# Two-layer decoder, attention core: products with the values split into two pieces between the phases of a head pair, context transposes split in two, first loads without their extra wait

### What is the reference?

```python
def _L1_xattn_ref(values, keys, query, mask, Wv, Wk, Wq, Wo, bo):
    N, S, E, H = (4, 256, 128, 16)
    D = E // H
    n, q_len = (query.shape[0], query.shape[1])
    v = (values @ Wv.T).reshape(n, -1, H, D)
    k = (keys @ Wk.T).reshape(n, -1, H, D)
    q = (query @ Wq.T).reshape(n, q_len, H, D)
    energy = jnp.einsum('nqhd,nkhd->nhqk', q, k)
    energy = jnp.where(mask == 0, jnp.float32(-1e+20), energy)
    attn = jax.nn.softmax(energy / np.sqrt(D), axis=3)
    out = jnp.einsum('nhqk,nkhd->nqhd', attn, v).reshape(n, q_len, E)
    return out @ Wo.T + bo
...
x = _layernorm(x + _L0_attn_ref(x, ...))             # rotary, no mask
x = _layernorm(x + _L0_xattn_ref(x, ctx_1024, ctx_1024))  # ALiBi, causal
x = _layernorm(x + _L0_ffn_ref(x, ...))              # 64 chosen tokens of 512: causal attention and FFN
x = _layernorm(x + _L1_attn_ref(x, ...))             # Gaussian bias
x = _layernorm(x + _L1_xattn_ref(ctx_1024, ctx_1024, x, mask, ...))
x = _layernorm(x + _L1_ffn_ref(x, ...))              # 8 experts, 2 per token
```

### What was edited?

Between the two phases of a pair, TensorE now issues half of a group's values (one tile of 128 keys, four heads) instead of the whole group after an odd pair. The group u // 2 - 1 gets its first half at even u and its second at u + 1; group 3 of the batch before gets its halves at u = 0 and 1. The four context transposes of 128 queries are issued as two and two, after pairs u % 4 = 2 and 3. The turn of maxima at u = 1 now precedes nothing but the next pair. In SyncE's queue the first loads of four cores no longer wait for the last scores of the core before; `load` itself still waits for the buffer's own last reader.

```diff
--- before.py
+++ after.py
@@ -447,7 +447,7 @@
             if be and a == 1:
                 st.then_inc(self.st_ready.sem, 1)
 
-        def heads(bm, be, u):
+        def begin(bm, be, u):
 
             if bm and u == 0:
                 pe.wait_ge(*self.feat[bm.buf].at(bm.feat))
@@ -455,8 +455,6 @@
                 if u % 4 == 0:
                     pe.wait_ge(*self.m_in[be.buf][u // 4].at((be.use + 1) * 32))
                 after(pe, self.exp_done, be.no * 8 + u - 1)
-            phase(bm, be, u, 0)
-            phase(bm, be, u, 1)
 
         def turn_m(b, half):
 
@@ -467,52 +465,56 @@
             last.then_inc(self.mt_ready.sem, 1)
             self.m_turned += 1
 
-        def values(b, grp):
-
-
-            if grp == 0:
-                pe.wait_ge(*self.va_ready.at(b.no + 1))
-            pe.wait_ge(*self.exp_done.at(b.no * 8 + 2 * grp + 2))
-            after(pe, self.ot_done, b.no * 4 + grp)
-            for kt in range(nqt):
-                lo, n = self.queries[kt]
-                for hh in range(4):
-                    last = nc.tensor.matmul(
-                        g.bank[6][PVW * hh:PVW * hh + PVW, lo:lo + n],
-                        g.VA[b.par][:, kt, 8 * (hh % 2) + 2 * grp + hh // 2, :],
-                        g.PT[grp % 2][:, hh, self.offset[kt]:self.offset[kt] + n],
-                        start=kt == 0, stop=kt == nqt - 1)
-            last.then_inc(self.pv_done.sem, 1)
-
-        def turn_context(b, qt):
-
-            after(pe, self.mts_done, self.m_turned)
-            after(pe, self.cx_done, self.turned)
-            pe.wait_ge(*self.ot_done.at(b.no * 4 + 4))
-            for grp in range(4):
+        def values(b, grp, kt):
+
+
+            if kt == 0:
+                if grp == 0:
+                    pe.wait_ge(*self.va_ready.at(b.no + 1))
+                pe.wait_ge(*self.exp_done.at(b.no * 8 + 2 * grp + 2))
+                after(pe, self.ot_done, b.no * 4 + grp)
+            lo, n = self.queries[kt]
+            for hh in range(4):
+                last = nc.tensor.matmul(
+                    g.bank[6][PVW * hh:PVW * hh + PVW, lo:lo + n],
+                    g.VA[b.par][:, kt, 8 * (hh % 2) + 2 * grp + hh // 2, :],
+                    g.PT[grp % 2][:, hh, self.offset[kt]:self.offset[kt] + n],
+                    start=kt == 0, stop=kt == nqt - 1)
+            if kt == nqt - 1:
+                last.then_inc(self.pv_done.sem, 1)
+
+        def turn_context(b, qt, half):
+
+            if half == 0:
+                after(pe, self.mts_done, self.m_turned)
+                after(pe, self.cx_done, self.turned)
+                pe.wait_ge(*self.ot_done.at(b.no * 4 + 4))
+            for grp in (2 * half, 2 * half + 1):
                 last = nc.tensor.transpose(g.bank[7][:, grp * P:(grp + 1) * P], g.OT[b.par][:, grp, qt * P:(qt + 1) * P],
                                            g.ident[:, :])
-            last.then_inc(self.cxt_ready.sem, 1)
-            self.turned += 1
+            if half == 1:
+                last.then_inc(self.cxt_ready.sem, 1)
+                self.turned += 1
 
         self.m_turned = self.turned = 0
 
         def step(j, bm, be, bc):
             for u in range(8):
-                heads(bm, be, u)
-                if u == 1:
-                    if be:
-                        after(pe, self.mts_done, self.m_turned)
-                        turn_m(be, 1)
-                    if bc:
-                        values(bc, 3)
-                elif u % 2 == 1 and be:
-                    values(be, u // 2 - 1)
+                begin(bm, be, u)
+                phase(bm, be, u, 0)
+                if be and u >= 2 and u % 2 < nqt:
+                    values(be, u // 2 - 1, u % 2)
+                if bc and u < nqt:
+                    values(bc, 3, u)
+                phase(bm, be, u, 1)
+                if be and u == 1:
+                    after(pe, self.mts_done, self.m_turned)
+                    turn_m(be, 1)
                 if bm and u == 5:
                     after(pe, self.mts_done, self.m_turned)
                     turn_m(bm, 0)
-                if bc and u % 4 == 3 and u // 4 < nqt:
-                    turn_context(bc, u // 4)
+                if bc and u % 4 >= 2 and u // 4 < nqt:
+                    turn_context(bc, u // 4, u % 2)
                 if self.tail and u % 2 == 1:
                     self.tail.run("tensor", pe, (j, u // 2))
 
@@ -1957,7 +1959,6 @@
             mask.sync(sp)
 
             def first_loads():
-                sp.wait_ge(*core_a0.st_ready.at(8 * B))
                 core_x0.first_loads(sp, (rows_q[1], rows_k[1]))
             split_x0_keys.wait_written(sp)
             split_x0.sync(sp, first_loads)
@@ -1966,7 +1967,6 @@
             split_x1_keys.sync(sp)
 
             def first_loads():
-                sp.wait_ge(*core_x0.st_ready.at(8 * B))
                 core_f0.first_loads(sp, rows_f)
             split_x1_keys.wait_written(sp)
             split_f0.sync(sp, first_loads)
@@ -1974,7 +1974,6 @@
             core_f0.sync(sp, rows_f)
 
             def first_loads():
-                sp.wait_ge(*core_f0.st_ready.at(8 * depths.NP))
                 core_a1.first_loads(sp, (rows_q[1], rows_k[1], rows_x), "qk")
             split_a1.sync(sp, first_loads)
             gauss.sync(sp, rows_x)
@@ -1984,7 +1983,6 @@
             core_a1.sync(sp, (rows_q[1], rows_k[1], rows_x))
 
             def first_loads():
-                sp.wait_ge(*core_a1.st_ready.at(8 * B))
                 core_x1.first_loads(sp, (rows_q[0], rows_k[2]))
             split_x1.sync(sp, first_loads)
             split_x1.wait_written(sp)
```

### Where does the old version spend its time?

The page is one execution under the profiler, slowest core; times in us unless marked ns, Lnnn a source line. Parts: engine busy times, 40 slices in busy tenths (PEclk is TensorE's granted clock), DMA queues, the critical chain, the costliest instruction groups (busy, mean ns, idle before and its releaser), DMA issues.

```text
span 1110.1 us, 20468 instructions
## 1 busy us (share of the span) xinstructions
PE 810.2 (73%) x7212; PEld 450.8 (41%) x7237; DVE 627.6 (57%) x1590; ACT 520.2 (47%) x867; POOL 182.6 (16%) x312
## 2 busy tenths in 40 slices
PE   6257777389997635966657777389999962999970
PEld 3013334224443322434413334213333442999970
DVE  3287774466764743426457775356666445555567
ACT  2237776525555321322717776405555532666630
POOL 3421110101110020000501110210000006403214
PEclk9659999569999775557959999759999985999995
DMA  5842204342101022000522210142120051212212
GB/s 155 230 134 69 58 9 156 102 104 60 56 7 73 14 72 70 6 1 1 164 65 65 65 34 2 52 103 63 31 59 2 2 228 48 72 48 67 66 39 71
DMA packets 75656, 75.56 MB, mean 68 GB/s; under 512 B 21472, under 2 KB 65248, under 8 KB 74800
## 3 DMA queue, kind: packets, MB, share of 16 engines
q1 hardware_dynamic: 72400, 64.10, 20.7%
q0 software_dynamic: 3168, 10.29, 2.7%
HBM read 50.66 MB, written 23.13 MB: 66 GB/s over the span
## 4 chain that ended last, share of the span: by engine, by line
PE 61%; DVE 14%; issue 7%; SPq 5%; DMA 5%; ACT 4%; POOL 4%; POOLq 0%; DVEq 0%; ACTq 0%
PE PS L413 13%; PE PS L429 12%; PE PS L480 12%; PE PS L1611 7%; DVE MS L574 7%; PE PS L493 4%; PE PS L1621 4%; SPq L666 3%; PE PS L420 2%; PE PS L173 1%; PE PS L827 1%; POOL experts_x L1522 1%; ACT X L858 1%; DMA rows_k<-parts 1%; POOL parts L300 1%
## 5 line engine op out<-in xcount | busy, mean ns | idle before, releaser
L574 DVE TENSOR_REDUCE MS<-PS 128x2 f32<-128x512 f32 (+2 forms) x576 | 341.0, 615 | 163.1 <-PE PS L429 101.9
L550 ACT ACTIVATE BIG<-PS 128x1024 f32<-128x1024 f32 (+2 forms) x288 | 260.1, 906 | 217.7 <-PE PS L429 156.9
L413 PE MATMUL PS<-BIG 62*128 62x256 bf16 (+1 forms) x1088 | 216.2, 287 | 132.2 <-DVE MS L574 56.8
L420 PE MATMUL PS<-BIG 64*128 64x256 bf16 (+1 forms) x1088 | 197.8, 273 | 0.9 <-issue 0.5
L413 PEld LDWEIGHTS PS<-BIG 62*128 62x128 bf16 x1088 | 70.3, 96 | 281.3 <-issue 189.3
L480 PE MATMUL PS<-BIG,VA 128*32 128x256 f32 (+1 forms) x2176 | 143.7, 377 | 3.4 <-ACT OT L529 3.4
L1611 PE MATMUL PS<-OT,VA 128*128 128x128 f32 x736 | 96.6, 279 | 0.4 <-ACT OT L1668 0.4
L1611 PEld LDWEIGHTS PS<-OT,VA 128*128 128x128 f32 x736 | 91.3, 195 | 0.6 <-ACT OT L1668 0.6
L480 PEld LDWEIGHTS PS<-BIG,VA 128*32 128x32 f32 x2176 | 62.2, 111 | 51.0 <-issue 30.2
L639 POOL CAST MB<-MS 128x16 bf16<-128x16 f32 (+1 forms) x72 | 14.2, 197 | 409.0 <-DVE MS L574 318.6
L589 DVE RECIPROCAL rsum<-PS 128x16 f32<-128x16 f32 x68 | 17.5, 257 | 109.9 <-PE PS L493 109.9
(11 more groups left out here) (218 smaller groups left out, 1092.7 us busy)
## 6 DMA issues: line engine op xcount, KB each, us to landing
rows_q<-parts SPq DMA_DIRECT2D x32, 192.0 KB, 2.4
rows_k<-parts SPq DMA_DIRECT2D x32, 192.0 KB, 2.1
BIG<-rows_q SPq DMA_DIRECT2D x64, 96.0 KB
BIG<-rows_k SPq DMA_DIRECT2D x64, 96.0 KB
BIG<-in_ex_w SPq DMA_DIRECT2D x3, 2048.0 KB, 12.0
BIG<-rows_q SPq DMA_DIRECT2D x64, 64.0 KB
BIG<-rows_k SPq DMA_DIRECT2D x64, 64.0 KB
OT<-experts_x SPq DMA_DIRECT2D x46, 64.0 KB, 1.8
```

The costliest lines, as they stand in the source:

```text
L413: return nc.tensor.matmul(g.bank[4 + a][:, first:first + kw], g.Q6[b.buf][rows, u, qt * P:(qt + 1) * P], g.K6[b.buf][rows, u, 0:kw], start ...
L420: return nc.tensor.matmul(g.bank[2 * (u % 2) + a][:, self.offset[kt]:self.offset[kt] + n], g.K6[b.buf][rows, u, kt * P:(kt + 1) * P], g.Q6 ...
L550: nc.scalar.activation(g.PT[grp % 2][:, 2 * (u % 2):2 * (u % 2) + 2, 0:self.width], g.bank2[u % 2][:, :, 0:self.width], ACT.Exp, scale=SCALE)\
L574: nc.vector.tensor_reduce(g.MS[:, 0:n, a, u], g.bank[4 + a][:, 0:n * w].rearrange("p (n k) -> p n k", n=n), axis=AX_X, op=ALU.max, negate= ...
```

### What were the times without the change?

| what | before |
|---|---|
| median of 3 runs | 1119.7 us (1118.48 to 1123.57) |
| profiled execution: its own time | 1111.88 us |
| profiled execution: its span | 1110.1 us |
| TensorE matmul busy | 810.2 us (73%) |
| VectorE busy | 627.6 us (57%) |
| ScalarE busy | 520.2 us (47%) |
| mean granted TensorE clock | 0.834 |
| reductions of maxima (L574), 576 | 341.0 us |
| exponentials (L550), 288 | 260.1 us |
| products with the values (L480), 2176 | 143.7 us |

### Did it help?

The edit cost 6.5% of the run time.

The kernel after takes 1193.47 us (median of 9 runs, 1189.57 to 1200.33), the kernel before 1120.16 us (10 runs): ratio 1.0655, interval [1.0629, 1.068]. The profiled execution after took 1190.49 us, its span is 1188.7 us. The same work is done (20464 instructions, 75.56 MB moved); TensorE is busy 71% of the span instead of 73%. The profiled execution before (1111.88 us) was shorter than any timed run of that kernel on record (at least 1114.74 us): the two profiles lie 78.6 us apart and the medians 73.3, so a stage's figure that is taken against that profile can be some microseconds too large.

What follows compares the result with a forecast made beforehand. The bound was TensorE's in-order queue: how soon each product with the values may start after its exponential. Losses of 24, 18, 15 and 0 us sum to 57, taken slightly lower, on 1120.16 us before: 1172 us, range 1140 to 1192.

Steps and rivals of the forecast that it cites:

- the masked cross attention: First half of values waits 0.6 to 1.0 us, four times per batch, with one phase to fill it: 24 us lost.
- the causal one: Causal attention: first halves wait 0.7 to 1.0 us each behind a phase of 0.59 us; net loss about 18 us.
- the two unbiased self-attentions: Waits of about 1.2 us replace VectorE's idle 0.65 us behind a block of values and exceed it: about 15 us lost.
- The deduction for overlap: Over the whole kernel: slightly less than the 57 us sum, since waits overlap the pieces moved; 5 us taken off.
- First loads: Loads at the start of cores: they follow earlier stages whose scores should long be done, so 0 us.
- The other side: Unbiased cores: exponentials and copies ready, split removes 0.65 us in 64 groups; 42 us faster, 1078 us; chance of faster 0.07.

### Why the prediction gave the right direction and too small a loss

**The main cause.** The first half of each group of values was moved to a place on TensorE's queue where its input isn't ready. It needs the exponential of the pair just before and a bank that ScalarE copies out only after that exponential; TensorE stops there 126 times for 92.4 us in all, where the kernel before waited 3.4 us for that copy. With the values alone put back to whole groups after the odd pair, and everything else of the change kept, the kernel took 1115.22 us instead of 1193.47: that place and the split cost 78.3 us, and the rest of the change gains some 5 us on the 1120.16 us of before. With the values split as in the change, but issued one pair later (and the context transposes whole), it took 1117.28 us and waited 5.1 us: it is the place that costs, and the splitting little beside it.

**What of the wait is what.** The prediction named two things that a first half waits for, the exponential (1.02 us of 128x1024, 0.81 us of 128x768) and the copy queued behind it (0.36 us, a little later still where the copy of the turned maxima stands between). With the copy moved ahead in ScalarE's order and TensorE's order untouched the kernel took 1140.66 us. So 52.8 us of the loss is the copy's place in ScalarE's queue, and the other 25.4 us, against the whole groups, are the exponential and the splitting; how much each of these two is was not separated. The Trainium skill, "TensorE: Matmul & The Clock Gate", the table at its head, calls ScalarE's queue a strict FIFO; the trace agrees, as the copy at 860.32 us ran only after the exponential begun at 859.15 and the copy begun at 860.07, and the order written in the program decided 52.8 us.

**Attentions with a bias matmul: right in kind, and in size partly by luck.** The prediction gave the masked cross attention 24 us and the causal one 18 us, from the argument that TensorE has one phase (0.86 or 0.59 us) to fill a longer wait and no idle time to win back. The chain of waits shows 22.0 and 18.9 us. In the masked one the single waits were 0.64 and 0.39 us, less than the 0.6 to 1.0 estimated, and 16.3 us in all. The total came out near 24 because of a cost that the sum left out: a half takes 0.57 us from its first matmul to the next phase (863.34 to 863.91), more than half of the 1.0 us from a whole group to the transposes behind it (807.65 to 808.65 before), an estimated 0.14 us per group or 4.5 us over 32 groups. In the causal one the waits make up the loss (18.9 us in 31 of them), but at 0.61 us each on average. The 0.7 to 1.0 us that the prediction named would make 22 to 32 us over 32 groups, and it doesn't say how it came from there to 18.

**The step that failed: the two unbiased self-attentions, 15 us predicted, 34.2 us measured** (17.4 up to the end of the first, 16.8 around the second). The prediction set a new wait of about 1.2 us per group of values against the 0.65 us that VectorE lost behind a block of values, as if the one replaced the other, and put what stays at 15 us for both. That term was mis-sized in the sum itself: 1.2 less 0.65 us, over the 64 groups that the prediction counts in its other case, make 35 us, and no reason is given for taking less than half. That 35 lies so near 34.2 is luck in part, since the one idle time doesn't replace the other: the new wait closes a loop of its own. First half (0.58 us), phase 1, phase 0, second half, phase 1, exponential, copy of turned maxima, copy of the bank, hand-over 0.14 us, next first half: 3.88 us from 153.17 to 157.05. Two rounds of such a loop, the second without a copy of turned maxima, and with two context halves in them, make 7.93 us for four pairs (the chain returns every 15.86 us per batch, for instance at 104.19 and 120.05), where before four pairs took 7.02 us (reductions at 154.05 and 161.07) and a batch 14.07 (143.86 to 157.93). Of these 0.9 us, 0.39 are longer waits of TensorE (0.81 and 1.05 us for the copy, where it waited 0.65 and 0.82 us for reductions before); the rest is added to its other time, in which values and context transposes now come in halves. VectorE, idle 0.65 us behind a group of values before, is now idle 0.68 and 1.34 us. That is 1.79 us per batch, 28.6 us over sixteen; the remaining 5.6 us lie in the first and last steps of the two cores, which were not taken apart. The price should have been taken from the length of the loop through the exponential and the copy, not from the idle time of VectorE that it displaces.

**The deduction for overlap was wrong too.** The prediction took 5 us off its sum of 57 us for pieces that fall into the waits. The chosen-token attention, left out of the sum, added 4.3 us with its surroundings instead, where TensorE's waits for the copy hardly count (at most 1.7 us); why is open. Both errors are small beside the 19 us of the unbiased ones; together the three put the time 1.5 us above the upper bound of 1192.

**First loads: right.** They were priced at 0, and TensorE's waits for the loads are nearly the same before and after (14.1 and 14.1 us for the chosen tokens, 8.4 and 8.7 us for the keys).

**The other side.** The prediction's strongest way to a gain was 42 us, if exponentials and copies were in time and VectorE's idle behind the groups vanished. With both halves one pair later they are in time (5.1 us of wait left) and VectorE does run seven reductions in a row; yet the kernel took 1117.28 us, 0.9962 [0.994, 0.9983] of before. The gain of the unbiased ones stays small: a batch of the first took 12.9 to 13.6 us instead of 14.1, and the chain of what ended last then runs through the landing of the maxima's rows (1.73 us each) in every batch. Against it stand 3.6 us that the split costs in the masked attention, where TensorE has no idle time.

**Not the clock.** The mean granted clock of the four large attentions from the first landing of the maxima's rows on (in the masked one, from the layer norm before it) was 0.95, 0.95, 0.95 and 0.90 before and 0.94, 0.97, 0.95 and 0.91 after, in order of time. In the first unbiased attention TensorE's granted clock was 1.00, the level of 2.4 GHz, in the stretch from 90.73 us on, before (to 147 us) as after (to 186 us), though TensorE was busy 42.66 of 56.27 us before and 71.95 of 95.27 us after. The Trainium skill, "TensorE: Matmul & The Clock Gate", in "Part 1: The HAM clock gate", says that idleness lowers the clock; no run here shows that in this stretch.

### What carries over to other kernels?

When work is moved earlier on an in-order queue, count the phases between it and the last thing that it waits for, and compare them with the whole latency: the producer, everything that its engine has queued between, and the hand-over. A single buffer adds its own emptying to that latency, so look at the consumer's order as well; here the place of one copy on ScalarE's queue was worth 52.8 us. Splitting a block to fill gaps can pay only where the bounded engine has gaps; where it had none, in the masked attention, the splitting itself cost 0.5 us in a batch of 19 us. When a new wait is set against an old one, multiply the difference out over all groups: here 0.55 us over 64 groups make 35 us, where the sum said 15.

### What did the runs show that had not been expected?

- Splitting is not free on TensorE: a half of eight matmul passes took 0.57 us to the next phase, a whole group of sixteen 1.0 us to what followed it, and the masked attention grew by 3.6 us when the values were only split and delayed. In the causal attention a batch then took no longer than before (14.53 against 14.60 us).
- Removing VectorE's idle time behind the groups of values gave almost nothing in all: a batch of the first self-attention fell only from 14.1 to between 12.9 and 13.6 us, with the landing of the maxima's rows (1.73 us) now on the chain that ended last.
- With the halves one pair later TensorE's granted clock fell from 1.00 to 0.50 (1.2 GHz) at 344 us, at the end of the causal attention, after 4 us in which the engine was busy 2.86 us, and stayed there to 352 us though it was busy throughout. Before the change it stayed at 1.00 there. That attention became 2.8 us longer, and all of it came in behind its last batch, around this stretch; this is one execution.
